# Graph layer with residual and layer norm on one core: listed edges transposed a step later, last two quads normalised on VectorE, GpSimd's chunk count read ahead of its scatter

## The chip, the cores and the metric

The kernel runs on 1 NeuronCore of one Trainium2 chip. The metric is the device time of one launch in microseconds (us), median over the runs shown; lower is better. Engines: PE is TensorE, PEld its weight loads, DVE is VectorE, ACT is ScalarE, POOL is GpSimd and SP is SyncE. A "q" behind the name (POOLq, SPq) is that engine's instruction queue.

## What is computed

100,000 nodes of 64 features, 50,000 edges that arrive sorted by destination, 32 features per edge. Each destination takes a softmax over its edges, sums the weighted messages, and goes through a linear layer, relu, residual and layer norm:

```python
h_src, h_dst = nfeats[src], nfeats[dst]
e = h_src @ attn_w[0, :IN_DIM] + h_dst @ attn_w[0, IN_DIM:] + attn_b[0]
e = jnp.where(e >= 0, e, NEG_SLOPE * e)
m = h_src @ proj_w[:, :IN_DIM].T + efeats @ proj_w[:, IN_DIM:].T
e_exp = jnp.exp(e - segment_max(e, dst)[dst])
alpha = e_exp / segment_sum(e_exp, dst)[dst]
z = segment_sum(alpha[:, None] * m, dst)
out = relu(jnp.concatenate([nfeats, z], axis=1) @ apply_w.T + apply_b)
return layernorm(x + out)
```

## The kernel before, in words

Nodes are cut into 447 windows of 224 nodes; as the edges are sorted, a window's edges lie together, and 128 edges from its first one are taken. Four windows make a quad: NQ = 112 quads, the last with three windows. The program is a software pipeline of steps q = 0 to 124, written out in full on every engine (`quads`). In step q the engines work on different quads: PE transposes the gathered edges of quad q (L809, L813), makes messages and scores of quad q-1 (L770, L775), destination scores of q-2 (L786), and the closing matmuls of quad q-9 (L821 bias, L824 node part, L828 weighted messages). DVE builds the one-hot weights `hot` of q-9 (L1226) and the sum with the residual, `r_sb`, of q-10 (L1242), with its statistics (L1259; L1202 to L1212). ACT takes logarithm and exponential of the variances of two quads in every even step (`scales`, L669, L672), and writes the normalised quad q-13 into `out_sb` (`normalise`, L681, eight instructions). SP loads inputs and stores `out_sb` (L544, a quad; L540, the last quad's three windows). POOL issues four indirect gathers per quad (L585), 448 in all.

Every order here is written by hand: an engine's instructions run in program order, and semaphores join the engines. Those that matter below: `s_h` (closing matmuls done, awaited by `r_sb`), `s_hot`, `s_norm` (a quad normalised by ACT; `r_sb` of quad e awaits it for quad e-4, as it has four buffers), `s_var` and `s_ln` (variances and scales), `s_shift` (DVE's last factor, L1218, once per pair of quads, awaited by the normalisation), `s_store` (a store has landed; `out_sb` has three slots).

A window with more than 128 edges is crowded. Edges beyond the 128 are put on a list of at most 256 ("listed edges", names with o_), which has a small path of its own. POOL gathers their inputs behind its last quad (L593 to L610); PE transposes them (L844, L846) in step NQ = 112, behind the closing matmuls of that step, and `o_wide`, their keys, in step 113 (L836); ACT copies the transposes (L701, L702); PE multiplies (L851 to L858, step 114); DVE and ACT do softmax and layer norm in steps 114 to 123, up to `o_out` (L1169). When all quads are stored, POOL scatters these rows over the output (L616, two indirect DMAs), which replaces the values that the main path stored there. Crowded windows that the list has no room for go to a repair loop that every compute engine enters behind its steps: it reads `total_i`, the number of chunks (`repair`, L425), and branches. For these inputs the number is zero. Then each engine runs the block's exit, line L47 in the trace: a DRAIN, and an exchange of semaphores by all engines.

In the last steps ACT normalises quad 109 in step 122, and only then takes the scales of quads 110 and 111; it normalises quad 110 in step 123, while DVE normalises quad 111 (L1393). The order of step 122 on ACT stands so:

```python
if isinstance(q, int) and q == NQ + 10:
    normalise()
    scales()
```

Of the kernel before, what the change touches and what calls it, by code (L numbers as in the profile page):

```python
# [18 lines left out]
P = 128  # L19
N_NODES, N_EDGES, F, FE = 100000, 50000, 64, 32  # L20
# [14 lines left out]
OT = 2  # L35
# [6 lines left out]
def gnn_kernel(nc, x, src, dst, ef, proj_w, attn_w, attn_b, apply_w, apply_b, out):  # L42
# [4 lines left out]
    with ctx:  # L47
# [367 lines left out]
        def all_stored(eng):  # L415

            for slot in range(3):
                n = len(range(slot, NQ, 3))
                extra = NW - 4 * (NQ - 1) - 1 if (NQ - 1) % 3 == slot else 0
                eng.wait_ge(s_store[slot], 16 * (n + extra + 1))  # L420
# [12 lines left out]
        def is_pair_step(q, j):  # L433

            return j % 2 == 0 and is_quad(q - 12)
# [14 lines left out]
        def _(sp):  # L450
# [74 lines left out]
            def step(q, j, i):  # L525

                load(q + 1, (j + 1) % RING)
                features(q + 4, (j + 4) % RING)
                m = q - 13
                if is_quad(m):  # L530
                    slot = (j - 13) % 3
                    if isinstance(m, int) and m == NQ - 1:
                        sp.wait_ge(s_norm_last, 1)
                    else:
                        sp.wait_ge(s_norm, m + 5)
                    if isinstance(m, int) and m == NQ - 1:
                        for w in range(NW - 4 * (NQ - 1)):
                            g = 4 * m + w
                            n_here = min(NPB, N_NODES - g * NPB)
                            sp.dma_start(out[g * NPB:g * NPB + n_here, :].rearrange("(p j) f -> p (j f)", j=2),  # L540
                                         out_sb[0:n_here // 2, slot, 2 * w:2 * w + 2, :]
                                         .rearrange("p c f -> p (c f)")).then_inc(s_store[slot], 16)
                    else:
                        sp.dma_start(out[bass.ds(m * (4 * NPB), 4 * NPB), :]  # L544
                                     .rearrange("(w p j) f -> p w (j f)", w=4, j=2),
                                     out_sb[:, slot, :, :].rearrange("p (w j) f -> p w (j f)", w=4)
                                     ).then_inc(s_store[slot], 16)
# [2 lines left out]
                nodes(q, q)  # L550
            quads(sp, step, NQ - 1 + 13)
            all_stored(sp)

        @block.gpsimd
        def _(pool):
# [51 lines left out]
            for t in range(OT):  # L609
                pool.indirect_dma_start(out=o_v[:, t, 0:F], out_offset=None, in_=x,  # L610
                                        in_offset=bass.IndirectOffsetOnAxis(ap=o_src[:, t:t + 1], axis=0)
                                        ).then_inc(s_o_vx, 16)
            pool.wait_ge(s_o_out, 1)
            all_stored(pool)
            for t in range(OT):
                pool.indirect_dma_start(out=out, out_offset=bass.IndirectOffsetOnAxis(ap=o_row_i[:, t:t + 1], axis=0),  # L616
                                        in_=o_out[:, t, :], in_offset=None, bounds_check=N_NODES - 1,
                                        oob_is_err=False).then_inc(s_o_store, 16)
            pool.wait_ge(s_o_store, 16 * OT)

            def fix(g):
                pool.wait_ge(s_where, g + 1)
                part(pool)
                edge = pool.value_load(chunk_i[0:1, 0:1], min_val=0, max_val=N_EDGES - P)
# [17 lines left out]
                               c_out[:].rearrange("p j f -> p (j f)")).then_inc(s_c_store, 16)  # L642
                pool.wait_ge(s_c_store, g * 16 + 16)
                part(pool)
            repair(pool, fix)


        @block.scalar
        def _(act):
# [3 lines left out]
            def step(q, j, i):  # L653
# [29 lines left out]
                                                    scale=rstd[:, (j - 13) % 4, b:b + 1])  # L683
                    last.then_inc(s_norm, 1)

                if isinstance(q, int) and q == NQ + 10:
                    normalise()
                    scales()
                else:
                    if is_pair_step(q, j):  # L690
                        scales()
                    if is_quad(m) and not (isinstance(q, int) and m == NQ - 1):
                        normalise()
                if is_batch_step(q, j, 3):
                    k = i * 3 + (j - 6) // 4
                    act.wait_ge(s_soft, k * 6 + 3)
                    ge(act, s_col, k)
                    nc.scalar.activation(weight[:], shifted[:], ACT.Exp).then_inc(s_exp, 1)
                if isinstance(q, int) and q == NQ + 1:
                    act.wait_ge(s_o_tr, 1)  # L700
                    nc.scalar.copy(o_vt[:].rearrange("p t e -> p (t e)"), o_vt_ps)  # L701
                    nc.scalar.copy(o_xt[:].rearrange("p t e -> p (t e)"), o_xt_ps).then_inc(s_o_cp, 1)  # L702
                if isinstance(q, int) and q == NQ + 5:
                    act.wait_ge(s_o_max, 1)
                    nc.scalar.activation(o_weight[:], o_drop[:], ACT.Exp).then_inc(s_o_exp, 1)
# [23 lines left out]
        def _(pe):  # L729
# [28 lines left out]
            def step(q, j, i):  # L758
# [73 lines left out]
                if isinstance(q, int) and q == NQ + 1:  # L832
# [2 lines left out]
                    for t in range(OT):  # L835
                        last = nc.tensor.transpose(o_key_ps[:, t * P:(t + 1) * P], o_wide[:, t, :], ident[:])  # L836
                    last.then_inc(s_o_key_row, 1)
                if isinstance(q, int) and q == NQ:
                    pe.wait_ge(s_cp, NQ)
                    pe.wait_ge(s_o_ef, 16 * OT)  # L840
                    pe.wait_ge(s_o_vx, 16 * OT)
# [66 lines left out]
        def _(dve):  # L908
# [272 lines left out]
            def step(q, j, i):  # L1181
# [204 lines left out]
                split(3)  # L1386
                batch(5)
                if isinstance(q, int) and q == NQ + 11:
                    slot, n = slot_round(j + 1, i, 13, 3)
                    dve.wait_ge(s_shift, NQ // 2)  # L1390
                    dve.wait_ge(s_store[slot], 16 * n)
                    for b in range(8):
                        last = nc.vector.tensor_scalar(out_sb[:, slot, b, :], r_sb[:, (NQ - 1) % 4, b, :],  # L1393
                                                       rstd[:, (NQ - 1) % 4, b:b + 1],
                                                       shift[:, (NQ - 1) % 4, b:b + 1], ALU.mult, ALU.add)
                    last.then_inc(s_norm_last, 1)
                if isinstance(q, int) and NQ <= q:
                    crowded_edges(q - NQ)
            quads(dve, step, NQ - 1 + 13)
# [125 lines left out]
```

## Time and profile before

| | us |
|---|---|
| median of 3 runs | 690.83 |
| lowest and highest | 688.94, 691.17 |
| the profiled execution's own time | 689.42 |
| its span, first to last instruction | 687.9 |
| busy: PE, DVE, POOL, ACT | 604.1, 599.0, 467.2, 443.3 |

Times in the rows are us from the start of the span. Behind an instruction, square brackets give how long its engine had been idle and what ended that. A row with x8 joins eight instructions. PE's ends are modelled, and successive matmuls overlap, so the pace is read from one start to the next.

### The profile page before, as it was taken

What the parts mean: (1) busy time and instruction counts of PE and PEld (TensorE: products, weight loads), DVE (VectorE), ACT (ScalarE), POOL (GpSimd) and SP (SyncE); (2) the same over time, 40 slices, a digit from 0 to 9 for tenths busy, and PEclk for the clock granted to TensorE, in tenths of its full rate; (3) what the DMA queues carried; (4) which work ended last, traced back from release to release, by engine and by line L of the source; (5) the groups of instructions that cost most, each with busy time, mean ns of one, the idle gap of its engine ahead of it and who ended that gap; (6) DMA issues with size and microseconds to landing.
All of it is one profiled execution on the core that took longest, in us unless ns stands there. A gap on an engine that the chain in (4) does not pass through costs nothing.

```text
span 687.9 us, 18376 instructions
## 1 busy us (share of the span) xinstructions
PE 604.1 (88%) x5196; PEld 546.3 (79%) x5196; DVE 599.0 (87%) x3037; ACT 443.3 (64%) x1275; POOL 467.2 (68%) x481
## 2 busy tenths in 40 slices
PE   4167799999999999999999999999999999997740
PEld 2156798998998898898998889998899899996640
DVE  4556488999999999999999999999999999998960
ACT  0012126777777677777777777786787687785580
POOL 0777777777777777777777777777777777772001
PEclk9659899999999999999999999999999999998765
DMA  3263334666666657666756766666667666642120
GB/s 96 49 152 78 72 82 113 146 161 149 143 152 151 148 142 159 151 141 145 165 143 147 159 147 142 165 148 141 148 151 156 146 160 151 158 107 58 47 67 24
DMA packets 200062, 88.66 MB, mean 129 GB/s; under 512 B 79843, under 2 KB 192567, under 8 KB 199960
## 3 DMA queue, kind: packets, MB, share of 16 engines
q1 hardware_dynamic: 184920, 72.07, 42.4%
q0 software_dynamic: 15040, 15.40, 12.9%
q8 instruction: 42, 0.69, 0.4%
q14 instruction: 60, 0.49, 0.2%
HBM read 61.51 MB, written 25.91 MB: 127 GB/s over the span
## 4 chain that ended last, share of the span: by engine, by line
POOL 63%; issue 20%; PE 7%; DVE 4%; ACT 2%; DMA 2%; POOLq 0%; SPq 0%; ACTq 0%; DVEq 0%
POOL v_sb L585 60%; ACT out_sb L681 2%; PE bank L824 1%; PE bank L828 1%; PE bank L770 1%; PE bank L775 1%; POOL win_src_i L568 1%; DMA v_sb<-in_x,src_now 1%; DVE r_sb L1242 1%; DVE stats L1259 1%; POOL win_dst_i L572 1%; PE bank L809 1%; DVE hot L1226 1%; PE bank L744 1%; DMA prev_i<-in_dst 1%
## 5 line engine op out<-in xcount | busy, mean ns | idle before, releaser
L585 POOL DMA_INDIRECT v_sb<-in_x,src_now x448 | 444.7, 993 | 136.6 <-issue 135.7
L681 ACT ACTIVATE out_sb<-r_sb,shift,rstd 112x64 f32<-112x64 f32 x888 | 305.5, 429 | 2.0 <-DVE shift L1218 2.0
L658 ACT COPY vt_sb<-bank 96x512 f32<-96x512 f32 x112 | 65.2, 582 | 206.7 <-PE bank L813 199.8
L824 PE MATMUL bank<-node_w,xt_sb 128*112 128x128 f32 x896 | 185.2, 289 | 0.0
L828 PE MATMUL bank<-y,hot 128*112 128x128 f32 x896 | 175.6, 278 | 4.2 <-DVE hot L1226 4.2
L824 PEld LDWEIGHTS bank<-node_w,xt_sb 128*112 128x112 f32 x896 | 129.9, 181 | 26.2 <-issue 26.2
L1259 DVE BATCH_NORM_STATS2 stats<-r_sb 112x6 f32<-112x64 f32 x896 | 145.4, 204 | 1.0
L828 PEld LDWEIGHTS bank<-y,hot 128*112 128x112 f32 x896 | 131.8, 182 | 5.5 <-DVE hot L1226 5.5
L770 PE MATMUL bank<-edge_w,vt_sb 96*128 96x128 f32 x896 | 122.3, 280 | 11.4 <-ACT xt_sb L660 8.0
L1226 DVE TENSOR_SCALAR hot<-order,pair_col,alpha 128x112 f32<-128x112 f32 x448 | 124.2, 343 | 0.3
L770 PEld LDWEIGHTS bank<-edge_w,vt_sb 96*128 96x128 f32 x896 | 110.8, 195 | 15.3 <-ACT xt_sb L660 12.3
L775 PE MATMUL bank<-attn_dst,xt_sb 128*112 128x112 f32 x896 | 109.4, 266 | 0.0
L775 PEld LDWEIGHTS bank<-attn_dst,xt_sb 128*112 128x112 f32 x896 | 101.5, 183 | 0.0
L1242 DVE SCALAR_TENSOR_TENSOR r_sb<-bank,x_sb 112x512 f32<-112x512 f32 x112 | 76.4, 682 | 24.4 <-ACT out_sb L681 15.1
L809 PE MATMUL bank<-ident,v_sb 128*96 128x128 f32 x448 | 72.2, 285 | 14.9 <-DMA v_sb<-in_x,src_now 12.4
L1269 DVE TENSOR_TENSOR y<-bank,parity 128x520 f32<-128x520 f32 x112 | 75.3, 672 | 8.0 <-PE bank L775 8.0
L813 PE MATMUL bank<-ident,x_sb 112*128 112x112 f32 x448 | 62.6, 262 | 0.0
L809 PEld LDWEIGHTS bank<-ident,v_sb 128*96 128x96 f32 x448 | 45.8, 128 | 19.2 <-DMA v_sb<-in_x,src_now 15.7
L660 ACT COPY xt_sb<-bank 128x448 f32<-128x448 f32 x112 | 59.6, 532 | 0.0
L813 PEld LDWEIGHTS bank<-ident,x_sb 112*128 112x128 f32 x448 | 50.8, 143 | 0.3
L821 PE MATMUL bank<-bias,ones 3*112 3x512 bf16 x112 | 47.7, 426 | 0.0
L1236 DVE TENSOR_SCALAR hot_t<-pair_b,part_f 112x512 bf16<-112x512 bf16 x112 | 38.6, 345 | 2.1 <-DMA pair_b<-pair_scratch 1.9
(246 smaller groups left out, 499.8 us busy)
## 6 DMA issues: line engine op xcount, KB each, us to landing
x_sb<-in_x SPq DMA_DIRECT2D x111, 224.0 KB
out<-out_sb SPq DMA_DIRECT2D x111, 224.0 KB
pair_b<-pair_scratch SPq DMA_DIRECT2D x112, 112.0 KB
v_sb<-in_edge_attr SPq DMA_DIRECT2D x448, 16.0 KB
v_sb<-in_x,src_now POOLq DMA_INDIRECT x448
dst_rows_i<-in_dst SPq DMA_DIRECT2D x1, 195.3 KB
local_scratch<-local SPq DMA_DIRECT2D x1, 120.0 KB, 2.1
pair_scratch<-pair SPq DMA_DIRECT2D x1, 120.0 KB
```

The costliest lines, as they stand in the source:

```text
L585: pool.indirect_dma_start(out=v_sb[:, j % VRING, w, 0:F], out_offset=None, in_=x, in_offset=bass.IndirectOffsetOnAxis(ap=src_now[:, j // 6 ...
L681: last = nc.scalar.activation(out_sb[:, slot, b, :], r_sb[:, (j - 13) % 4, b, :], ACT.Identity, bias=shift[:, (j - 13) % 4, b:b + 1], scal ...
L770: nc.tensor.matmul(bank[2][:, at:at + P], vt_sb[:, (j - 1) % 2, w, :], edge_w[:], start=True, stop=True)
L775: last = nc.tensor.matmul(bank[5][0:PW, at:at + PW], xt_sb[:, (j - 1) % RING, w, :], attn_dst[:], start=True, stop=True)
L809: nc.tensor.transpose(vt_ps[:, w, :], v_sb[:, slot, w, :], ident[:])
L813: last = nc.tensor.transpose(xt_ps[:, w, :], x_sb[:, j, w, :], ident[0:PW, 0:PW])
L824: nc.tensor.matmul(h[0:PW, at:at + 2 * F], xt_sb[:, (j - 9) % RING, w, :], node_w[:], start=False, stop=False)
L828: last = nc.tensor.matmul(h[0:PW, at:at + 2 * F], hot[:, (j - 9) % 2, w, :], y2[:, (j - 9) % RING, w, :, 0:F], start=False, stop=(w == 3))
L1226: last = nc.vector.tensor_scalar(hot[:, (j - 9) % 2, w, :], order[:], pair_col[:, bass.ds(c * 4 + w, 1)], alpha[:, kc % 3, at + w:at + w + ...
L1242: nc.vector.scalar_tensor_tensor(r_sb[:, (j - 10) % 4, :, :].rearrange("p c f -> p (c f)"), h_ps[(j - 10) % 2][0:PW, :], 0.0, x_sb[:, (j - ...
L1259: last = nc.vector.bn_stats(stats[:, (j - 10) % 4, b, :], r_sb[:, (j - 10) % 4, b, :])
L1269: nc.vector.tensor_tensor(y2[:, (j - 1) % RING, :, :, :], y_ps.unsqueeze(2).to_broadcast([P, 4, 2, F + 1]), parity[:, bass.ds(a * 4, 4), : ...
```

## The change

Four parts. The transposes of the listed edges on PE move from step NQ to step NQ+1, behind the key transposes there, and ACT's copies of them move from the end of its step NQ+1 to the start of NQ+2, which leaves ACT's order there as it was. DVE normalises quad 110 as well as 111, ACT stops at 109 and takes the scales of the last pair ahead of it; SP takes the last two quads' stores on DVE's semaphore. POOL reads the chunk count before it waits for `o_out` and the stores. The wait for the scatter's landing moves from POOL (where it stays only in the repair loop) to SP's end.

```diff
--- before.py
+++ after.py
@@ -529,8 +529,8 @@
                 m = q - 13
                 if is_quad(m):
                     slot = (j - 13) % 3
-                    if isinstance(m, int) and m == NQ - 1:
-                        sp.wait_ge(s_norm_last, 1)
+                    if m >= NQ - 2:
+                        sp.wait_ge(s_norm_last, m - NQ + 3)
                     else:
                         sp.wait_ge(s_norm, m + 5)
                     if isinstance(m, int) and m == NQ - 1:
@@ -550,6 +550,7 @@
                 nodes(q, q)
             quads(sp, step, NQ - 1 + 13)
             all_stored(sp)
+            sp.wait_ge(s_o_store, 16 * OT)
 
 
 
@@ -610,15 +611,17 @@
                 pool.indirect_dma_start(out=o_v[:, t, 0:F], out_offset=None, in_=x,
                                         in_offset=bass.IndirectOffsetOnAxis(ap=o_src[:, t:t + 1], axis=0)
                                         ).then_inc(s_o_vx, 16)
+            pool.wait_ge(s_total, 1)
+            total = pool.value_load(total_i[0:1, 0:1], min_val=0, max_val=2 * NW + N_EDGES // P)
             pool.wait_ge(s_o_out, 1)
             all_stored(pool)
             for t in range(OT):
                 pool.indirect_dma_start(out=out, out_offset=bass.IndirectOffsetOnAxis(ap=o_row_i[:, t:t + 1], axis=0),
                                         in_=o_out[:, t, :], in_offset=None, bounds_check=N_NODES - 1,
                                         oob_is_err=False).then_inc(s_o_store, 16)
-            pool.wait_ge(s_o_store, 16 * OT)
 
             def fix(g):
+                pool.wait_ge(s_o_store, 16 * OT)
                 pool.wait_ge(s_where, g + 1)
                 part(pool)
                 edge = pool.value_load(chunk_i[0:1, 0:1], min_val=0, max_val=N_EDGES - P)
@@ -642,7 +645,9 @@
                                c_out[:].rearrange("p j f -> p (j f)")).then_inc(s_c_store, 16)
                 pool.wait_ge(s_c_store, g * 16 + 16)
                 part(pool)
-            repair(pool, fix)
+            with pool.If(total > 0):
+                with pool.Fori(0, total) as g:
+                    fix(g)
 
 
         @block.scalar
@@ -683,23 +688,19 @@
                                                     scale=rstd[:, (j - 13) % 4, b:b + 1])
                     last.then_inc(s_norm, 1)
 
-                if isinstance(q, int) and q == NQ + 10:
+                if q == NQ + 2:
+                    act.wait_ge(s_o_tr, 1)
+                    nc.scalar.copy(o_vt[:].rearrange("p t e -> p (t e)"), o_vt_ps)
+                    nc.scalar.copy(o_xt[:].rearrange("p t e -> p (t e)"), o_xt_ps).then_inc(s_o_cp, 1)
+                if is_pair_step(q, j):
+                    scales()
+                if is_quad(m) and m < NQ - 2:
                     normalise()
-                    scales()
-                else:
-                    if is_pair_step(q, j):
-                        scales()
-                    if is_quad(m) and not (isinstance(q, int) and m == NQ - 1):
-                        normalise()
                 if is_batch_step(q, j, 3):
                     k = i * 3 + (j - 6) // 4
                     act.wait_ge(s_soft, k * 6 + 3)
                     ge(act, s_col, k)
                     nc.scalar.activation(weight[:], shifted[:], ACT.Exp).then_inc(s_exp, 1)
-                if isinstance(q, int) and q == NQ + 1:
-                    act.wait_ge(s_o_tr, 1)
-                    nc.scalar.copy(o_vt[:].rearrange("p t e -> p (t e)"), o_vt_ps)
-                    nc.scalar.copy(o_xt[:].rearrange("p t e -> p (t e)"), o_xt_ps).then_inc(s_o_cp, 1)
                 if isinstance(q, int) and q == NQ + 5:
                     act.wait_ge(s_o_max, 1)
                     nc.scalar.activation(o_weight[:], o_drop[:], ACT.Exp).then_inc(s_o_exp, 1)
@@ -835,7 +836,7 @@
                     for t in range(OT):
                         last = nc.tensor.transpose(o_key_ps[:, t * P:(t + 1) * P], o_wide[:, t, :], ident[:])
                     last.then_inc(s_o_key_row, 1)
-                if isinstance(q, int) and q == NQ:
+                if isinstance(q, int) and q == NQ + 1:
                     pe.wait_ge(s_cp, NQ)
                     pe.wait_ge(s_o_ef, 16 * OT)
                     pe.wait_ge(s_o_vx, 16 * OT)
@@ -1386,14 +1387,14 @@
                 split(3)
                 batch(5)
                 if isinstance(q, int) and q == NQ + 11:
-                    slot, n = slot_round(j + 1, i, 13, 3)
                     dve.wait_ge(s_shift, NQ // 2)
-                    dve.wait_ge(s_store[slot], 16 * n)
-                    for b in range(8):
-                        last = nc.vector.tensor_scalar(out_sb[:, slot, b, :], r_sb[:, (NQ - 1) % 4, b, :],
-                                                       rstd[:, (NQ - 1) % 4, b:b + 1],
-                                                       shift[:, (NQ - 1) % 4, b:b + 1], ALU.mult, ALU.add)
-                    last.then_inc(s_norm_last, 1)
+                    for m in (NQ - 2, NQ - 1):
+                        dve.wait_ge(s_store[m % 3], 16 * (m // 3 + 1))
+                        for b in range(8):
+                            last = nc.vector.tensor_scalar(out_sb[:, m % 3, b, :], r_sb[:, m % 4, b, :],
+                                                           rstd[:, m % 4, b:b + 1], shift[:, m % 4, b:b + 1],
+                                                           ALU.mult, ALU.add)
+                        last.then_inc(s_norm_last, 1)
                 if isinstance(q, int) and NQ <= q:
                     crowded_edges(q - NQ)
             quads(dve, step, NQ - 1 + 13)
```

TensorE, steps 112 and 113, before: the end of the closing matmuls of quad 103, then the transposes of the listed edges (`o_v`, `o_x`), then destination scores and closing matmuls of the next step.

```order
L824 MATMUL bank<-node_w,xt_sb 112x128
L828 MATMUL bank<-y,hot 112x128
L844 MATMUL bank<-ident,o_v 96x128 [waits s_o_vx,s_o_x,s_o_ef,s_cp]
L844 MATMUL bank<-ident,o_v 96x128
L846 MATMUL bank<-ident,o_x 64x128 x2
L786 MATMUL bank<-sd_parts,hot_t 128x6 [waits s_hot_t,s_parts]
L786 MATMUL bank<-sd_parts,hot_t 128x6 x3
L821 MATMUL bank<-bias,ones 112x512 [waits s_r]
L824 MATMUL bank<-node_w,xt_sb 112x128
L828 MATMUL bank<-y,hot 112x128 [waits s_hot]
```

The same place now: the closing matmuls of quad 104 end, then the keys, then the listed edges, then the logits' transpose of step 114.

```order
L825 MATMUL bank<-node_w,xt_sb 112x128
L829 MATMUL bank<-y,hot 112x128
L837 MATMUL bank<-ident,o_wide 128x128 [waits s_o_key,s_parts]
L837 MATMUL bank<-ident,o_wide 128x128
L845 MATMUL bank<-ident,o_v 96x128 [waits s_o_vx,s_o_x,s_o_ef,s_cp]
L845 MATMUL bank<-ident,o_v 96x128
L847 MATMUL bank<-ident,o_x 64x128 x2
L796 MATMUL bank<-ident,logit_l 16x128 [waits s_alpha,s_logit]
L822 MATMUL bank<-bias,ones 112x512 [waits s_r]
```

The wait on `s_o_vx` and its fellows stands behind step 113's closing matmuls, no longer ahead of them.

ScalarE, steps 121 to 123, before: the normalisation of quad 108, the listed edges' scale, quad 109, scales, quad 110.

```order
L681 ACTIVATE out_sb<-r_sb,shift,rstd 112x64 [waits s_store0,s_shift]
L681 ACTIVATE out_sb<-r_sb,shift,rstd 112x64 x7
L708 ACTIVATE o_ln<-o_moments,eps_col 128x2 [waits s_o_var]
L710 ACTIVATE o_rstd<-o_ln 128x2 [waits s_o_ln]
L681 ACTIVATE out_sb<-r_sb,shift,rstd 112x64 [waits s_store1,s_shift]
L681 ACTIVATE out_sb<-r_sb,shift,rstd 112x64 x7
L669 ACTIVATE ln_var<-var,eps_col 112x16 [waits s_var]
L672 ACTIVATE rstd<-ln_var 112x16 [waits s_ln]
L681 ACTIVATE out_sb<-r_sb,shift,rstd 112x64 [waits s_store2,s_shift]
L681 ACTIVATE out_sb<-r_sb,shift,rstd 112x64 x7
L425 TENSOR_LOAD total_i [waits s_total]
```

Now:

```order
L686 ACTIVATE out_sb<-r_sb,shift,rstd 112x64 [waits s_store0,s_shift]
L686 ACTIVATE out_sb<-r_sb,shift,rstd 112x64 x7
L709 ACTIVATE o_ln<-o_moments,eps_col 128x2 [waits s_o_var]
L711 ACTIVATE o_rstd<-o_ln 128x2 [waits s_o_ln]
L674 ACTIVATE ln_var<-var,eps_col 112x16 [waits s_var]
L677 ACTIVATE rstd<-ln_var 112x16 [waits s_ln]
L686 ACTIVATE out_sb<-r_sb,shift,rstd 112x64 [waits s_store1,s_shift]
L686 ACTIVATE out_sb<-r_sb,shift,rstd 112x64 x7
L425 TENSOR_LOAD total_i [waits s_total]
```

The scales stand ahead of quad 109, and quad 110's eight instructions are gone from ScalarE (VectorE has them).

GpSimd's end, before: the last gather, the scatter, the repair's count and branch.

```order
L610 DMA o_v<-in_x,o_src 128x64
L616 DMA out<-o_out,o_row_i 100000x64 [waits s_store1,s_store2,s_store0,s_o_out]
L616 DMA out<-o_out,o_row_i 100000x64
L425 TENSOR_LOAD total_i [waits s_total,s_o_store]
L425 ISA x2
L426 COMPARE_AND_BRANCH
L427 UNCONDITIONAL_BRANCH
```

Now:

```order
L611 DMA o_v<-in_x,o_src 128x64
L615 TENSOR_LOAD total_i [waits s_total]
L615 ISA x2
L619 DMA out<-o_out,o_row_i 100000x64 [waits s_store1,s_store2,s_store0,s_o_out]
L619 DMA out<-o_out,o_row_i 100000x64
L648 COMPARE_AND_BRANCH
L649 UNCONDITIONAL_BRANCH
L625 REGISTER_ALU [waits s_o_store]
```

The load of the count is ahead of the scatter, and between the scatter and the branch nothing is awaited.

## Rows read from the trace of the kernel before

**Rows 1.** The profile's page: span, then the costliest group (columns in the words above).

```profile
span 687.9 us, 18376 instructions
...
L585 POOL DMA_INDIRECT v_sb<-in_x,src_now x448 | 444.7, 993 | 136.6 <-issue 135.7
```

**Rows 2.** PE in order of time: start us, us, engine, line, operation, tiles [idle before <-releaser].

```profile
625.29 0.63 PE L844 MATMUL bank<-ident,o_v 128*96 128x128 f32 x2 [3.67 <-DMA o_v<-in_x,o_src]
...
626.14 0.29 PE L786 MATMUL bank<-sd_parts,hot_t 112*128 112x6 bf16 x4
...
627.53 0.63 PE L828 MATMUL bank<-y,hot 128*112 128x128 f32 x2
...
630.51 0.64 PE L836 MATMUL bank<-ident,o_wide 128*128 128x128 f32 x2
630.94 0.42 PE L795 MATMUL bank<-ident,logit_l 128*16 128x128 f32 x1
```

**Rows 3.** DVE in order of time, steps 112 to 114.

```profile
622.42 0.17 DVE L1282 TENSOR_TENSOR sd_parts<-sd_rest,sd_parts 112x8 bf16<-112x8 f32 x1
...
624.41 0.68 DVE L1242 SCALAR_TENSOR_TENSOR r_sb<-bank,x_sb 112x512 f32<-112x512 f32 x1
626.47 0.26 DVE L1300 TENSOR_TENSOR ds_parts<-bank,parity 128x96 f32<-128x96 f32 x1 [1.37 <-PE bank L786]
...
630.76 0.69 DVE L1242 SCALAR_TENSOR_TENSOR r_sb<-bank,x_sb 112x512 f32<-112x512 f32 x1 [0.87 <-PE bank L828]
```

**Rows 4.** ACT in order of time, steps 115 to 123.

```profile
636.78 2.76 ACT L681 ACTIVATE out_sb<-r_sb,shift,rstd 112x64 f32<-112x64 f32 x8 [1.80 <-DVE shift L1218]
...
660.15 5.40 ACT L681 ACTIVATE out_sb<-r_sb,shift,rstd 112x64 f32<-112x64 f32 x16
...
665.88 2.75 ACT L681 ACTIVATE out_sb<-r_sb,shift,rstd 112x64 f32<-112x64 f32 x8
668.53 0.29 ACT L669 ACTIVATE ln_var<-var,eps_col 112x16 f32<-112x16 f32 x1
...
669.31 2.76 ACT L681 ACTIVATE out_sb<-r_sb,shift,rstd 112x64 f32<-112x64 f32 x8 [0.24 <-DVE shift L1218]
```

**Rows 5.** DVE in order of time, steps 121 to 123.

```profile
663.00 0.69 DVE L1242 SCALAR_TENSOR_TENSOR r_sb<-bank,x_sb 112x512 f32<-112x512 f32 x1 [0.65 <-ACT out_sb L681]
...
669.10 0.17 DVE L1218 SCALAR_TENSOR_TENSOR shift<-mean,rstd 112x16 f32<-112x16 f32 x1 [3.44 <-ACT rstd L672]
669.31 1.87 DVE L1393 TENSOR_SCALAR out_sb<-r_sb,rstd,shift 112x64 f32<-112x64 f32 x8
671.10 0.53 DVE L1169 TENSOR_SCALAR o_out<-o_r,o_moments,o_rstd 128x64 f32<-128x64 f32 x2
```

**Rows 6.** Chain that ended last, from 660 us: start us, us, what.

```profile
672.10 0.32 SPq L544
...
673.47 2.52 DMA out<-out_sb
...
678.21 1.00 POOL out L616
```

**Rows 7.** Line L47, the block's exit: duration ns min/median/max, first and last start us.

```profile
L47 ACTq DRAIN  x1: 1312/1312/1312, 670.8 to 670.8; - x1
...
L47 SPq DRAIN  x1: 7/7/7, 676.2 to 676.2; - x1
L47 POOLq DRAIN  x1: 6271/6271/6271, 681.4 to 681.4; - x1
```

**Rows 8.** Tile o_out: the scatter's landing.

```profile
DMA to landing us min/median/max: 2.1/2.2/2.2
```

**Rows 9.** Windows: us, then busy PE, PEld, DVE, ACT, POOL; PEclk, DMA share, GB/s.

```profile
625.20:631.30 6.10, 6.01 (x29) 5.02 (x29) 3.92 (x23) 1.74 (x6) 0.00 (x0) 0.50 0.21 54
```

**Rows 10.** PE in order of time, step 119 and its end.

```profile
653.59 0.67 PE L821 MATMUL bank<-bias,ones 3*112 3x512 bf16 x1
...
658.07 1.42 PE L871 MATMUL bank<-o_yw,o_mask 128*128 128x65 f32 x8
```

## Prediction

> **What bounds the kernel now.** I read the profile's page first, for where the time is at all, and then only the last 70 us, as the change touches nothing earlier. The profile's page says that GpSimd's 448 gathers set the pace of the middle [rows 1]: 444.7 us busy and 136.6 us of issue time. Their order and number stay, so some 620 us of the span stay with them. The reader is to see in the other views that from there on no single engine bounds the end: it is a chain that goes from engine to engine, so time is won only where the chain itself waits.
>
> Then the timelines of PE, DVE and ACT from step 112 on. PE stands idle for 3.67 us in front of the listed edges' transposes, until a gather lands [rows 2]. Behind it, in PE's order, stand the destination scores and closing matmuls of step 113, which need nothing of that gather. DVE pays for it twice: 1.37 us for the scores and 0.87 us for the closing matmuls of quad 104 [rows 3]. After that DVE, ACT and PE wait for each other alone.
>
> Then ACT and DVE in steps 121 to 123. DVE stands 3.44 us before its last factor, for ACT's scales [rows 5], and ACT does those scales behind quad 109, 2.65 us after it could [rows 4]. Quad 110's normalisation on ACT, 669.31 to 672.07, releases the last stores.
>
> Last, the chain of waits and the exit line: last store issued at 673.47 and landed at 675.99, second scatter on GpSimd from 678.21 to 679.21 [rows 6]; it lands 2.2 us after it started, at 680.4 [rows 8]. Only then does GpSimd read its count, branch, and enter a DRAIN at 681.4 that takes 6.27 us, to 687.67, the end of the span but for 0.2 us [rows 7].
>
> **The transposes a step later: 2.2 us.** With the wait gone, PE's scores of step 113 need the parts that DVE finishes at 622.59 [rows 3], and so are done before DVE asks for them. DVE's residual sum of that step ends at 625.09 (624.41 + 0.68), and L1300 follows at once, not at 626.47: 1.37 us. PE's closing matmuls of quad 104 now wait only for `hot`, which DVE finished by 624.41. I price what follows at the slow pace of before, where the granted clock was 0.50 [rows 9], the 1.2 GHz level: 2.98 us from the first weighted product to the keys (627.53 to 630.51), so they end at 627.4; DVE was ready for them at 629.89 (630.76 − 0.87) and, 1.37 us ahead, is so at 628.5. So the 0.87 us goes too. Sum 2.24 us.
>
> What is late next? Behind quad 104 on PE come the keys, 0.43 us (630.51 to 630.94), and the moved transposes, 0.85 us (625.29 to 626.14) [rows 2], ended at 628.7; then the logits' transpose, which DVE wants behind the residual sum, at 631.45 − 2.24 = 629.2. It starts at 628.7 and takes 0.42 us; that just fits. The gathers had landed by 625.29 [rows 2], and the moved wait now stands at 627.8, so it costs nothing; its cover is 2.5 us. ACT's two copies come behind the transposes and may hold the scales of step 114 for a few tenths; a quad later ACT waits 1.80 us for DVE's factor [rows 4], which takes that up. From there on DVE, ACT and PE release one another, so the lead of 2.2 us is handed through to step 121. Bounds: at most the whole idle time, 3.67 us; at least about 1.3 us, if PE works on quad 111 at its slow pace: behind L871, which begins at 658.07 and takes 1.42, a quad at 4.48 (658.07 − 653.59) ends at 663.97 [rows 10], and the last residual sum, at 663.00 [rows 5], would be 0.9 late. I take 2.2, since DVE's two waits are the ones that pass the delay on.
>
> **Scales first, two quads on DVE: 2.2 us.** In the old frame, so as not to count the first term twice: ACT is free at 665.88. Scales and last factor take 0.78 us (668.53 to 669.31) [rows 4], so DVE starts on quad 110 at 666.66. A quad costs DVE 1.79 us (669.31 to 671.10) [rows 5], two end at 670.24, and `o_out` 0.5 us later. ACT's quad 109 ends at 669.4 (2.75 us behind the scales), so its store is issued first, and quad 110's behind it. The last quad's three issues then start at 670.27, against 672.46 before (the store of quad 110 at 672.10, and one issue): 2.2 us. What is queued behind: `o_out`, which GpSimd needs only after all stores have landed, at about 673.8, so its 670.8 is hidden. DVE's wait for slot 0 asks for the store of quad 108, which ACT ended at 665.55; at 2.52 us for a store [rows 6] it landed by 668.4, and DVE asks at 668.45. Lower bound 1.4 us: quad 110's store now goes out directly behind quad 109's, and if a third of such a store's 2.52 us is still ahead of the last ones when they are issued, 0.8 us is given back. Upper bound 2.9, quad 110's 2.76 us on ACT with the wait for the factor. I take 2.2, since the issues of the last quad set the end in both orders.
>
> **Count read early, landing awaited by SP: 2.2 us.** The load of the count moves into GpSimd's idle time between its last gather and the stores, and costs nothing there. With nothing awaited behind the scatter, GpSimd enters its DRAIN when the second scatter leaves it, 679.21 in the old frame, and not at 681.4. SP's new wait ends with the landing at 680.4, its own DRAIN took 7 ns, and both lie inside GpSimd's DRAIN. No row shows that DRAIN with a scatter still in flight. Its cost from both sides: if it ends with something that hangs on the landing, the gain is 0; if its clock runs from the moment that the queue meets it, at the earliest with the second scatter's start at 678.21, the gain is 3.2. I take a fixed 6.27 us from the scatter's end, 2.2 us, as GpSimd had been idle for 1 us when it began and it still took that long: it did not look like a wait for data.
>
> **Sum.** 2.2 + 2.2 + 2.2 = 6.6 us. The profiled execution took 689.42 us, 1.5 us more than its span, and the sum against it is 682.8. That execution lies 1.4 us under the median of 690.83; against the median it is 684.2. I say 683.5.
>
> **Rivals.**
>
> *The DRAIN is tied to the landing.* Then GpSimd only waits in another place: the third term is 0, and the time 685.0 (686.4 by the median). For it: ACT's DRAIN took 1.31 us, and that was a wait for its own running quad [rows 7]; SP's took 7 ns, so a DRAIN as such is nothing. Against it: the idle GpSimd before it. Chance 0.25. The Trainium skill's page "VectorE: DVE Perf Modes" (The DRAIN you can't avoid) says that the DRAINs of a program's frame take about 12 ns on all five engines. By that rule GpSimd's 6.27 us could only be a wait for something unfinished, and the time would be this rival's. SP's 7 ns agrees with the page, GpSimd's row does not.
>
> *The first term is hidden.* The lead of step 113 is lost on the way, because some wait from 632 to 663 us is on PE or on a store and not on DVE. The other terms stay: 685.0. For it: DVE waited for ACT at 663.00 for 0.65 us [rows 5], so ACT has a say; against it, ACT itself waits for DVE there, 1.80 us in step 115 [rows 4]. Chance 0.1.
>
> *PE stays at the lower level through the tail.* It would then need, from 624.41: 2.98, 0.43 and 0.85 for quad 104 and the transposes, seven quads at 4.48 [rows 10], and some 6 us for the rest of the listed edges' work (an estimate: its 0.85, 0.43, 0.42 and 1.42 us of [rows 2, 10], doubled), together 41.7 us. The last residual sum would start at 666.1, 3.1 us later than now; with the other two terms the time is 688.1, or 689.5 by the median: no change. It decides from the point where PE, and not DVE, ends last in most steps. PE had 6.01 us of work in the 6.10 us of the slow stretch [rows 9], but idle time in others, so this takes a slow level in all of them. Chance 0.05.
>
> *Slower: the DRAIN is longer with a scatter in flight.* If it retires what is outstanding in rounds, of which the idle one cost 6.27 us, two scatters outstanding make it three rounds, 18.8 us. It would begin at 679.21 − 4.4 = 674.8 and end at 693.6, which gives 695.3 us. It decides from a DRAIN of 12.9 us (6.27 + 6.6) up. No row shows rounds, and the scatter lands 1.2 us after the DRAIN begins. Chance 0.03.
>
> *The change does not do what it says.* The order of the instructions shows the moves, and the only other thing is that the count is not zero; the engines branched at once before. Chance 0.01.
>
> **How the numbers follow.** My forecast has 0.56. About 0.3% of 690.83, 2.1 us, is what a measurement of this kernel can tell from no change: 688.8 to 692.9. The forecast, the tied DRAIN and the hidden first term, 0.91 together, are all below 688.8; I move 0.04 of it to no change for terms that all come out at their low ends. So faster 0.87, same 0.09, slower 0.04. The range: its low end is the profiled sum with the upper bounds of the DRAIN (1.0 us more) and of the second term (0.7), 681.1; its high end takes in the two rivals at 686.4 and a low second or first term (0.7 to 0.9 us), 687.3. The cases at 689.5 and 695 are left out.
>
> **What would show it.** In the changed kernel's profile: no idle time of PE before the listed transposes, L1300 at once behind the residual sum, the next residual sum without a wait for PE; scales ahead of quad 109 on ACT, DVE's factor some 2.6 us nearer to its variances, and 16 instructions on DVE in 3.6 us; last store issue about 4.4 us earlier; GpSimd's DRAIN within 0.2 us of the scatter's end and 6.3 us long. A DRAIN of some 8.5 us would be the tied one. The forecast is wrong if the DRAIN lasts longer than that, or if the last residual sum starts no earlier than 662 us.

## The result, and the profile after

| | before | changed |
|---|---|---|
| median, 6 runs each (us) | 691.0 | 681.86 |
| lowest and highest | 687.96, 692.28 | 679.66, 683.68 |
| profiled execution: time, span | 689.42, 687.9 | 683.68, 682.1 |

The ratio is 0.9871, with a 95% interval of 0.985 to 0.9893: 9.1 us by the medians, against a forecast of 683.5 in a range of 681.1 to 687.3. The profiled execution of the changed kernel is its slowest of six. It comes to the place of the change late: DVE's last score part of step 112 starts at 624.23, and not at 622.42 [rows 3], behind gathers that the change does not touch (GpSimd's last one starts at 626.35, and at 622.70 before). So the spans differ by 5.8 us only, and the comparison below goes by stretches that begin at that score part.

The page of the changed kernel (busy us, mean ns of one, idle before):

```profile
span 682.1 us, 18375 instructions
...
L586 POOL DMA_INDIRECT v_sb<-in_x,src_now x448 | 447.2, 998 | 136.7 <-issue 136.3
```

GpSimd's gathers still take two thirds of the span, 447.2 us and 444.7 before [rows 1].

PE in order of time, steps 113 and 114 (start us, us, what, idle time before in brackets):

```profile
624.43 0.26 PE L787 MATMUL bank<-sd_parts,hot_t 112*128 112x6 bf16 x4 [0.43 <-DVE sd_parts L1283]
...
626.35 0.47 PE L829 MATMUL bank<-y,hot 128*112 128x128 f32 x2 [0.91 <-DVE hot L1227]
...
628.81 0.63 PE L837 MATMUL bank<-ident,o_wide 128*128 128x128 f32 x2
629.24 0.63 PE L845 MATMUL bank<-ident,o_v 128*96 128x128 f32 x2
```

The 3.67 us before the listed edges' transposes [rows 2] are gone: they follow the keys at once, and what PE now waits for is DVE's work of the same step.

DVE in order of time, steps 112 to 114 and 121 to 123:

```profile
624.23 0.15 DVE L1283 TENSOR_TENSOR sd_parts<-sd_rest,sd_parts 112x8 bf16<-112x8 f32 x1
...
626.22 0.68 DVE L1243 SCALAR_TENSOR_TENSOR r_sb<-bank,x_sb 112x512 f32<-112x512 f32 x1
626.82 0.24 DVE L1301 TENSOR_TENSOR ds_parts<-bank,parity 128x96 f32<-128x96 f32 x1
...
630.14 0.69 DVE L1243 SCALAR_TENSOR_TENSOR r_sb<-bank,x_sb 112x512 f32<-112x512 f32 x1
...
662.35 0.69 DVE L1243 SCALAR_TENSOR_TENSOR r_sb<-bank,x_sb 112x512 f32<-112x512 f32 x1 [0.64 <-ACT out_sb L686]
...
665.80 0.18 DVE L1219 SCALAR_TENSOR_TENSOR shift<-mean,rstd 112x16 f32<-112x16 f32 x1 [0.78 <-ACT rstd L677]
666.01 3.66 DVE L1394 TENSOR_SCALAR out_sb<-r_sb,rstd,shift 112x64 f32<-112x64 f32 x16
```

DVE's waits of 1.37 and 0.87 us [rows 3] are gone. From the last score part of step 112 to the last residual sum it is 38.12 us (624.23 to 662.35), against 40.58 (622.42 to 663.00 [rows 3, 5]): 2.46 us. The wait before the last factor is 0.78 us, not 3.44 [rows 5], and the 16 instructions of two quads take 3.66 us.

ACT in order of time, steps 114 and 115, and steps 121 and 122:

```profile
630.34 0.37 ACT L693 COPY o_vt<-bank 96x256 f32<-96x256 f32 x1 [2.21 <-PE bank L847]
...
636.13 2.76 ACT L686 ACTIVATE out_sb<-r_sb,shift,rstd 112x64 f32<-112x64 f32 x8 [1.78 <-DVE shift L1219]
...
665.23 0.29 ACT L674 ACTIVATE ln_var<-var,eps_col 112x16 f32<-112x16 f32 x1
...
665.67 2.74 ACT L686 ACTIVATE out_sb<-r_sb,shift,rstd 112x64 f32<-112x64 f32 x8
```

A quad behind the copies of the listed edges ACT still waits 1.78 us for DVE's factor (1.80 before [rows 4]). At the end the scales stand ahead of quad 109. The chain of waits at the end:

```profile
669.70 0.33 SPq L540
...
670.57 1.77 DMA out<-out_sb
...
673.76 1.82 POOLq L47
```

From the last residual sum to the last store's landing (670.57 + 1.77 = 672.34) it is 9.99 us, against 12.99 (663.00 to 675.99 [rows 5, 6]): 3.0 us. Line L47, the exit, and the second scatter on GpSimd:

```profile
L47 POOLq DRAIN  x1: 8101/8101/8101, 673.8 to 673.8; - x1
...
L47 SPq DRAIN  x1: 7/7/7, 677.0 to 677.0; - x1
```

```profile
674.57 1.00 POOL L619 DMA_INDIRECT out<-o_out,o_row_i  x1 [0.30 <-issue]
```

GpSimd's queue meets the DRAIN at 673.76, while the scatters still run, and leaves it at 681.86 (673.76 + 8.10), which is 6.29 us behind the second scatter's end at 675.57. Before, it began 2.2 us behind the scatter and took 6.27 [rows 7]. From the store's landing to the end of the span it is 9.8 us, against 11.9: 2.1 us. The three stretches give 2.46 + 3.0 + 2.1 = 7.6 us of the 9.1; the rest is within what executions of one kernel differ by (the interval of the ratio stands for 7.4 to 10.4 us of 691).

### The profile page after: what moved, and what is told of

The parts are those of the page before. It is cut to its first block, busy times and chain, and to the rows that moved or that the text cites. A ratio compares the mean times of both kernels' runs of the same rounds, so it can differ in the third digit from the quotient of the medians.

```text
span 682.1 us, 18375 instructions
## 1 busy us (share of the span) xinstructions
PE 601.6 (88%) x5196; PEld 542.4 (80%) x5196; DVE 600.5 (88%) x3045; ACT 440.0 (65%) x1267; POOL 469.7 (69%) x481
## 4 chain that ended last, share of the span: by engine, by line
POOL 47%; DVE 19%; issue 17%; PE 9%; ACT 3%; DMA 2%; POOLq 1%; SPq 0%; DVEq 0%
POOL v_sb L586 46%; DVE hot L1227 4%; DVE stats L1260 4%; DVE r_sb L1243 2%; ACT out_sb L686 2%; DVE y L1270 2%; PE bank L825 2%; PE bank L771 2%; PE bank L829 1%; PE bank L776 1%; PE bank L810 1%; DMA v_sb<-in_x,src_now 1%; PE bank L745 1%; PE bank L814 1%; POOL win_src_i L569 1%
## 5 line engine op out<-in xcount | busy, mean ns | idle before, releaser
L586 POOL DMA_INDIRECT v_sb<-in_x,src_now x448 | 447.2, 998 | 136.7 <-issue 136.3
L686 ACT ACTIVATE out_sb<-r_sb,shift,rstd 112x64 f32<-112x64 f32 x880 | 302.4, 429 | 1.8 <-DVE shift L1219 1.8
L825 PE MATMUL bank<-node_w,xt_sb 128*112 128x128 f32 x896 | 183.3, 287 | 0.0
L825 PEld LDWEIGHTS bank<-node_w,xt_sb 128*112 128x112 f32 x896 | 128.2, 179 | 25.7 <-issue 25.7
L829 PEld LDWEIGHTS bank<-y,hot 128*112 128x112 f32 x896 | 130.0, 179 | 8.5 <-DVE hot L1227 8.5
L771 PEld LDWEIGHTS bank<-edge_w,vt_sb 96*128 96x128 f32 x896 | 110.5, 194 | 14.7 <-ACT xt_sb L665 11.9
```

The lines of the kernel that those rows point to most:

```text
L586: pool.indirect_dma_start(out=v_sb[:, j % VRING, w, 0:F], out_offset=None, in_=x, in_offset=bass.IndirectOffsetOnAxis(ap=src_now[:, j // 6 ...
L686: last = nc.scalar.activation(out_sb[:, slot, b, :], r_sb[:, (j - 13) % 4, b, :], ACT.Identity, bias=shift[:, (j - 13) % 4, b:b + 1], scal ...
L771: nc.tensor.matmul(bank[2][:, at:at + P], vt_sb[:, (j - 1) % 2, w, :], edge_w[:], start=True, stop=True)
L825: nc.tensor.matmul(h[0:PW, at:at + 2 * F], xt_sb[:, (j - 9) % RING, w, :], node_w[:], start=False, stop=False)
L829: last = nc.tensor.matmul(h[0:PW, at:at + 2 * F], hot[:, (j - 9) % 2, w, :], y2[:, (j - 9) % RING, w, :, 0:F], start=False, stop=(w == 3))
```

## The experiments

Eight kernels, in two groups, each group on one chip beside its own runs of the kernel before (median 688.21 us in the first, 691.42 in the second). Ratios are to those, with 95% intervals.

| kernel | median us | ratio | interval |
|---|---|---|---|
| transposes alone | 685.62 | 0.9961 | 0.9936 to 0.9986 |
| scales and two quads alone | 684.85 | 0.9954 | 0.9926 to 0.9982 |
| exit alone | 685.49 | 0.9968 | 0.9941 to 0.9995 |
| changed, early DRAIN added | 675.67 | 0.9833 | 0.9784 to 0.9883 |
| changed, DRAIN in the middle | 682.82 (one run) | | |
| before, early DRAIN added | 685.97 | 0.9930 | 0.9907 to 0.9953 |
| changed, early DRAIN, ScalarE helps | 677.84 | 0.9819 | 0.9789 to 0.9849 |
| changed, once more | 681.68 | 0.9864 | 0.9838 to 0.9889 |

### The three parts, one at a time

The theory was that the three terms are independent and add; the rivals, that the first is lost on the way, that the second needs the others, and that the DRAIN is tied to the landing.

Transposes alone:

```diff
-                if isinstance(q, int) and q == NQ:
+                if isinstance(q, int) and q == NQ + 1:
                     pe.wait_ge(s_cp, NQ)
                     pe.wait_ge(s_o_ef, 16 * OT)
```

> The kernel before with the listed edges' transposes one step later and nothing else. If the three parts add up, this one is worth 2.2 us of 691, a ratio of about 0.997: no idle time of PE before the listed transposes, and 38 us from DVE's last score part of step 112 to its last residual sum, against 40.6 before. If the first term is hidden on the way, the ratio is 1.000 and that stretch is 40.6 us. If the part also gives back what the sum of 6.6 us missed of the measured 9.1, the ratio is 0.993.

DVE in order of time, step 112 and step 121:

```profile
621.86 0.15 DVE L1282 TENSOR_TENSOR sd_parts<-sd_rest,sd_parts 112x8 bf16<-112x8 f32 x1
...
659.98 0.69 DVE L1242 SCALAR_TENSOR_TENSOR r_sb<-bank,x_sb 112x512 f32<-112x512 f32 x1 [0.63 <-ACT out_sb L681]
```

38.12 us, the same as in the whole change, and a ratio of 0.9961. (ACT's copies stay at the end of its step NQ+1 in this run.) The first term reaches the end; the rival that it is hidden falls.

Scales first and two quads on DVE, alone (the changed kernel's lines for ACT, DVE and SP's wait):

```diff
-                if isinstance(q, int) and q == NQ + 10:
-                    normalise()
-                    scales()
-                else:
-                    if is_pair_step(q, j):
-                        scales()
-                    if is_quad(m) and not (isinstance(q, int) and m == NQ - 1):
-                        normalise()
+                if is_pair_step(q, j):
+                    scales()
+                if is_quad(m) and m < NQ - 2:
+                    normalise()
...
+                    for m in (NQ - 2, NQ - 1):
+                        dve.wait_ge(s_store[m % 3], 16 * (m // 3 + 1))
...
```

> The kernel before with the scales ahead of quad 109 on ScalarE and quads 110 and 111 on VectorE, and nothing else. If the parts add up: 2.2 us by the prediction's sum, 3.0 us as the changed kernel's stretch from the last residual sum to the last store's landing shows (10.0 us against 13.0), a ratio of 0.996. Rival: the stretch got shorter by the other parts, and alone it stays at 11 us or more.

DVE's last residual sum, and the chain's last store:

```profile
660.95 0.69 DVE L1238 SCALAR_TENSOR_TENSOR r_sb<-bank,x_sb 112x512 f32<-112x512 f32 x1 [0.64 <-ACT out_sb L681]
...
664.61 3.66 DVE L1389 TENSOR_SCALAR out_sb<-r_sb,rstd,shift 112x64 f32<-112x64 f32 x16
```

```profile
668.29 0.33 SPq L540
...
669.16 1.81 DMA out<-out_sb
```

10.02 us from 660.95 to 670.97, so 3.0 us and not 2.2 belong to this part alone. The issue of the last quad's first store comes 7.34 us behind the residual sum, against 9.46 (663.00 to 672.46): 2.1 us, as forecast. The other 0.85 us is behind it: 2.68 us from that issue to the landing, against 3.53. The last store itself takes 1.81 us and not 2.52 [rows 6].

The exit, alone:

```diff
             all_stored(sp)
+            sp.wait_ge(s_o_store, 16 * OT)
...
+            pool.wait_ge(s_total, 1)
+            total = pool.value_load(total_i[0:1, 0:1], min_val=0, max_val=2 * NW + N_EDGES // P)
             pool.wait_ge(s_o_out, 1)
...
-            pool.wait_ge(s_o_store, 16 * OT)
...
```

> The kernel before with the count read early and the scatter's landing awaited by SyncE, and nothing else. A fixed DRAIN from the scatter's end: GpSimd's DRAIN ends 6.3 us after the second scatter leaves the engine, 2.1 us saved, a ratio of 0.997. A DRAIN tied to the landing: it ends 7.3 us after the landing as before, ratio 1.000.

GpSimd's second scatter, and line L47:

```profile
675.43 1.00 POOL L619 DMA_INDIRECT out<-o_out,o_row_i  x1 [0.30 <-issue]
```

```profile
L47 POOLq DRAIN  x1: 8099/8099/8099, 674.6 to 674.6; - x1
```

The DRAIN starts at 674.61 by the chain and ends at 682.71, 6.28 us behind the scatter's end at 676.43. Tied to the landing, it would have ended 7.3 us behind 677.6, at 684.9. That rival falls.

Together the three ratios make 0.9884 (their product), the whole change 0.9871 and 0.9864: they add, as far as these intervals can tell.

### What the DRAIN is for

That GpSimd's DRAIN takes 6.3 us whether its engine was idle before or not says that it is no wait for the scatter, but not what it is. Theory: a fixed cost of entering it. Rival: it retires what the indirect transfers left behind, and its time goes with their number. If so, a DRAIN entered in GpSimd's idle 45 us takes that off the end.

```diff
+            pool.drain()
             pool.wait_ge(s_total, 1)
             total = pool.value_load(total_i[0:1, 0:1], min_val=0, max_val=2 * NW + N_EDGES // P)
             pool.wait_ge(s_o_out, 1)
```

> The changed kernel with one more DRAIN on GpSimd, behind its last gather and ahead of the count, in some 45 us in which it has nothing to do. If a DRAIN costs a fixed 6.3 us whenever it is entered, the early one takes some 6.3 us in idle time, the last one still ends 6.3 us after the scatter, and the time stays at 681.9 (ratio to before 0.987). If the 6.3 us retire what the 460 indirect transfers left behind, the last DRAIN has only two transfers to retire and ends within 1 us or so of the scatter: some 5 us less, 677 (ratio 0.980).

The early DRAIN's line, the last gather and the second scatter, and the exit:

```profile
L614 POOLq DRAIN  x1: 11827/11827/11827, 613.9 to 613.9; - x1
```

```profile
618.72 0.94 POOL L611 DMA_INDIRECT o_v<-in_x,o_src  x1 [0.30 <-issue]
...
668.77 1.00 POOL L620 DMA_INDIRECT out<-o_out,o_row_i  x1 [0.31 <-issue]
```

```profile
L47 POOLq DRAIN  x1: 3058/3058/3058, 668.0 to 668.0; - x1
...
L47 SPq DRAIN  x1: 7/7/7, 671.2 to 671.2; - x1
```

The early one ends at 625.7 (613.9 + 11.83), some 6.1 us behind the last gather's end at 619.66 (it stands in the queue from 613.9 on, while the gathers run). The last one ends at 671.03, only 1.26 us behind the scatter. The scatter landed 2.2 us behind its start, at 670.97: now it is the landing that ends the DRAIN. The fixed cost falls. From the second scatter's start to the end of the span it is 2.6 us, against 7.5 in the changed kernel.

The same DRAIN in the middle, behind half of the gathers:

```diff
                 ge(pool, s_tr, q - VRING + 1)
                 part(pool)
+                if q == NQ // 2:
+                    pool.drain()
```

> The changed kernel with the extra DRAIN on GpSimd in the middle, behind 224 of its 448 gathers, and none behind the last gather. If a DRAIN's time goes with the indirect transfers since the one before, each of the two takes about half: some 3 us at the end in place of 6.3. If any number of transfers costs the same, the last one still ends 6.3 us behind the scatter. The time itself says little, as the middle one holds up the gathers.

The middle DRAIN's line, the gathers beside it and the second scatter, and the exit:

```profile
L586 POOLq DRAIN  x1: 19432/19432/19432, 306.4 to 306.4; - x1
```

```profile
320.98 0.94 POOL L588 DMA_INDIRECT v_sb<-in_x,src_now  x1 [0.30 <-issue]
326.58 0.94 POOL L588 DMA_INDIRECT v_sb<-in_x,src_now  x1 [4.66 <-issue]
...
676.36 1.00 POOL L621 DMA_INDIRECT out<-o_out,o_row_i  x1 [0.30 <-issue]
```

```profile
L47 POOLq DRAIN  x1: 5474/5474/5474, 675.6 to 675.6; - x1
```

The last one starts at 675.55 by the chain and ends at 681.02, 3.66 us behind the scatter's end at 677.36, with 236 transfers since the DRAIN before. The middle one ends at 325.8, 3.9 us behind the gather before it (end 321.92), with 234, and holds up the next gather by 4.66 us. With 470 it was 6.29, with 468 (the early one of the run before) 6.1, with two 1.26. So the time grows with the number of indirect transfers since the last DRAIN, by an estimate of 11 ns each (2.63 us for the 234 between 236 and 470). What exactly is retired no run here shows. The number was also never varied apart from the bytes moved and the time passed. Time alone fits less well: from the early DRAIN's 468 transfers to the exit's 470, gathers or scatters that end at 619.66 and 675.57, 56 us pass for some 0.2 us more, and 236 transfers in 352 us cost no more than 234 in the first 322 us. Bytes are left open.

The kernel before with the early DRAIN alone:

```diff
+            pool.drain()
             pool.wait_ge(s_o_out, 1)
             all_stored(pool)
```

> The kernel before with the extra DRAIN behind its last gather, and nothing else. If the early DRAIN retires the transfers, the last one, entered 1 us after the landing with an idle engine, ends within some 1.5 us: some 5 us less than before, ratio 0.993. If the gain of the earlier run came from the order of the exit and not from what is retired, the last DRAIN stays at 6.27 us and the ratio is 1.000.

```profile
L47 POOLq DRAIN  x1: 213/213/213, 683.7 to 683.7; - x1
```

Entered with both scatters landed, the last DRAIN takes 0.21 us in place of 6.27, and the ratio is 0.993, as expected (5.5 us by the medians). The order of the exit is not needed for it.

### A version that beats both

The early DRAIN, and ScalarE takes two of quad 111's eight blocks:

```diff
...
+                        if m == NQ - 1:
+                            sp.wait_ge(s_norm, NQ + 3)
...
+                if q == NQ + 11:
+                    last_m = NQ - 1
+                    act.wait_ge(s_shift, NQ // 2)
+                    act.wait_ge(s_store[last_m % 3], 16 * (last_m // 3 + 1))
+                    for b in range(6, 8):
+                        last = nc.scalar.activation(out_sb[:, last_m % 3, b, :], r_sb[:, last_m % 4, b, :],
...
+                    last.then_inc(s_norm, 1)
...
-                        for b in range(8):
+                        for b in range(8 if m == NQ - 2 else 6):
```

> The changed kernel with the early DRAIN, and ScalarE normalises two of quad 111's eight blocks. Against the kernel with the early DRAIN alone, 0.5 us less, as VectorE has 14 instructions at 0.224 us to do and not 16: ratio to before 0.982 to 0.983, not to be told from it by the times; the trace should show the last store's issue 3.1 us and not 3.7 us behind VectorE's factor.

DVE's last quads and SP's stores in order of time, then the exit:

```profile
663.76 0.17 DVE L1231 SCALAR_TENSOR_TENSOR shift<-mean,rstd 112x16 f32<-112x16 f32 x1 [0.78 <-ACT rstd L680]
...
663.97 3.21 DVE L1406 TENSOR_SCALAR out_sb<-r_sb,rstd,shift 112x64 f32<-112x64 f32 x14
...
667.35 1.62 SPq L542 DMA_DIRECT2D out<-out_sb  x3
```

```profile
L47 POOLq DRAIN  x1: 3064/3064/3064, 671.8 to 671.8; - x1
```

The DRAIN behaves as with the early DRAIN alone. ScalarE's help is a miss: the first store's issue comes 3.59 us behind the start of the factor, against 3.90 in the changed kernel (665.80 to 669.70), 0.3 and not 0.5 us or more. VectorE's instructions do take 0.45 us less (3.21 and 3.66), but 0.17 us of SP's queue, its second wait among them, stand between their end at 667.18 and that issue; in the changed kernel it is 0.03 us (669.67 to 669.70). In times it can't be told from the early DRAIN alone.

The changed kernel was run once more beside it:

> The changed kernel once more, on the same chip as the one with the early DRAIN added. Ratio 0.987 as before; 3 to 5 us slower than that one if the early DRAIN's gain is real.

```profile
676.26 1.00 POOL L619 DMA_INDIRECT out<-o_out,o_row_i  x1 [0.30 <-issue]
```

```profile
L47 POOLq DRAIN  x1: 8099/8099/8099, 675.4 to 675.4; - x1
```

Its ratio is 0.9864, 3.8 us slower by the medians than the version with the early DRAIN on the same chip (681.68 against 677.84), as expected. The intervals of the two ratios still touch (0.9838 to 0.9889 and 0.9789 to 0.9849); the trace settles it, with 6.28 us from the scatter's end to the DRAIN's end here, and 1.26 there.

## Why the prediction was right

**The transposes.** Right, by its own steps. L1301 follows the residual sum at once, the next residual sum waits for nothing, and the moved transposes stand behind the keys without a wait. It came to 2.46 us for 2.24; the run with this part alone shows the same 38.12 us. That ACT's copies may hold the scales a few tenths did not happen: the scales start at 630.95, and DVE has the last variance ready only at 630.91. By one of its own signs the forecast was wrong: the last residual sum was to start before 662 us, and starts at 662.35. The sign was given in absolute time, and the profiled execution comes to the place of the change 1.81 us late; from the last score part on the sum is 2.46 us nearer. The rival with TensorE at its lower level did not come: in the windows view of the changed kernel (columns as in [rows 9])

```profile
623.30:662.35 39.05, 29.72 (x184) 24.36 (x182) 35.73 (x183) 26.69 (x84) 3.08 (x4) 0.87 0.20 52
```

the granted clock of that stretch is 0.87 of full speed, so the lower one of its two levels (1.2 and 2.4 GHz) did not hold throughout, and PE is busy for 29.72 of its 39.05 us. In the same stretch before (621.50 to 663.00) the clock is 0.75 and PE busy for 32.85 of 41.50 us. (That rival's sum, 41.7 us, is 41.6 by its own terms, which changes nothing.)

**Scales first, two quads on DVE.** The mechanism was right, the size was not: 3.0 us measured, 2.2 forecast, 2.9 given as the upper bound. Line L544 of the changed kernel, which starts last with quad 110's store:

```profile
L544 SPq DMA_DIRECT2D out<-out_sb x111: 317/349/773, 112.6 to 668.8; - x111
```

The step that was mis-sized is the last one, "the issues of the last quad set the end in both orders". They set the time of the issue, 2.1 us earlier as forecast. But the landing behind it also shrank by 0.85 us. The last store's own time goes with the order in every profile: 2.43 to 2.69 us in the four kernels with the old one, 1.77 to 1.81 in the six with the new one. A likely reason, which no run tests by itself, is that quad 110's store now leaves 0.9 us ahead of the last quad's first one (668.8 and 669.70), and before 0.36 us ahead (672.10 and 672.46). The lower bound had feared the opposite, that quads 109 and 110 would now be in the way. They do leave one behind the other, at 668.44 and 668.8, but nothing was given back.

**The exit.** The 2.2 us came as forecast (2.1), the rival with the DRAIN tied to the landing fell, and so did the one with more rounds. The reason given was half right: "a fixed 6.27 us from the scatter's end" holds for this kernel, with its 470 transfers, but the DRAIN isn't fixed. It grows with the number of indirect transfers since the last DRAIN. Its sign in the profile did not come either: the DRAIN was to start at the scatter's end and be 6.3 us long, and 8.5 us was to mean the tied one. It starts at 673.76, before the second scatter does, and is 8.10 us long. Only its end, 6.29 us behind the scatter's, tells the two apart. It is also not blind to the landing, as was argued: where little is left to retire, it ends with the landing (671.03 and 670.97 us). The Trainium skill's page "VectorE: DVE Perf Modes" (The DRAIN you can't avoid) gives some 12 ns, on all five engines, for the DRAINs that the runtime puts into a program's preamble and postamble. The prediction applied that to line L47, which is an exit in the kernel itself, and the page does not say that it covers one. At L47 the kernel before shows 7 and 8 ns on SyncE and TensorE, 63 ns on VectorE and 6,271 ns on GpSimd; a wait for unfinished data, which the prediction drew from the page, is not what GpSimd's was.

**The sum.** 6.6 us forecast; 7.6 us by the stretches; 9.1 us by the first medians, and 9.7 in the repetition (691.42 to 681.68). The 0.2 and 0.8 us above are the part of the difference that the two profiles show. The other 1.5 to 2 us are not settled: the interval of the first comparison reaches down to 7.4 us, that of the repetition to 7.7. That the time fell into the range is in part luck, since the first term has no fixed size. With the old order PE waits as long as the gather happens to be late: 3.67 and 3.80 us in the profiles of the kernel before and of the scales alone, but 5.10 and 5.07 in those of the exit alone and of the kernel before with the early DRAIN. PE in the exit alone:

```profile
622.39 0.63 PE L849 MATMUL bank<-ident,o_v 128*96 128x128 f32 x2 [5.10 <-DMA o_v<-in_x,o_src]
```

From the last score part of step 112 to the last residual sum these four take 40.58, 40.66, 42.05 and 42.03 us, and the six with the transposes moved 38.06 to 38.24. So the first term is worth 2.5 us in some executions and 4.0 in others, and the prediction sized it from one with a short wait. By the mean of the four, 41.3 us, it would be 3.2 us, which is 0.75 us of what is open; four profiles are too few to tell.

## What to carry over

At the end of a pipelined kernel, look for the instruction in an engine's order that waits for something which those behind it don't need, and for work that is done in the order of the loop where the last round wants another: these two gave 2.5 and 3.0 us here. Judge such a wait by more than one profile, as its length can change from execution to execution. Then look at the exit itself. In this kernel, with its 470 indirect transfers, a DRAIN in GpSimd's idle time took most of the exit's DRAIN off the end: 6.3 us at the end became 0.2 us with nothing in flight, and the changed kernel gained another 4 us or so.

## What was not expected of the hardware

GpSimd's DRAIN at the exit took 6.27 us with an idle engine and all data landed, after 470 indirect transfers; 3.66 us behind the scatter after 236; and 0.21 us after two that had landed. Here it could be paid in advance, in idle time, by a DRAIN behind the last gather.
